# Extra, unread TensorE products ahead of two Householder rows and of the maxima's transposition in each round

## The diff under test

A function `idle_products(n)` is added to TensorE's list. It takes the bank that the next `fill` will take, without taking it from the ring, waits until it is drained, and makes n products of 128 x 128 weights (`spread`, group 0) with 128 x 512 columns (all of `spread`), in fp32r, into that bank. Nobody reads them; the bank is overwritten by the next fill. It is called with n = 5 at places 1 and 4 of `beside` ahead of a Householder row (rounds 0 to 10), and ahead of `max_rows` in each of the 24 rounds with attention.

```diff
+            def idle_products(n):
+
+                b = ring.next % 8
+                wait(pe, ring.drained[b], ring.n[b])
+                for _ in range(n):
+                    mm(ring.banks[b][:, 0:4 * P], lhsT=spread[:, 0, :], rhs=spread[:, :, :].rearrange("p g q -> p (g q)"),
+                       start=True, stop=True)
...
                 k, j, w = steps_at(r, i)
                 entries_pe(r, i)
                 if k is not None:
+                    if i in (1, 4):
+                        idle_products(5)
                     householder(k)
...
                 if t is not None:
+                    idle_products(5)
                     max_rows(t)
                     beside(r, 2)
```

## The program it belongs to

```python
def block(x, c, ...):                       # blocks 0 and 1; 16 heads of 18
    m0, m1, m2, m3, m4, m5 = split(silu(c) @ W_ada + b_ada, 6)
    h = layernorm(x) * (1 + m1) + m0
    x = x + m2 * attention(h)               # softmax(q k^T / sqrt(18)) v, projected
    h = layernorm(x) * (1 + m4) + m3
    return x + m5 * (gelu(h @ W1 + b1) @ W2 + b2)     # 288 -> 1152 -> 288
...
def rotation(x, cond, P, W, b):             # block 2
    U, _ = jnp.linalg.qr(P)                 # P is 288 x 64
    A = skew(silu(cond) @ W.T + b)          # 64 x 64 for each sequence
    z = x @ U
    return x + (z @ expm(A) - z) @ U.T
...
# block 3: as blocks 0 and 1, with the MLP of 4 experts, top 2 of a softmax gate
```

## Baseline

| | |
|---|---|
| time, median of 3 runs | 1909.04 us (1902.68 to 1916.56) |
| profiled execution: its time / its span | 1922.27 us / 1920.5 us |
| mean granted TensorE clock | 0.937 |
| TensorE matmul (PE) busy | 1690.9 us, 88% |
| TensorE weight load (PEld) busy | 1450.5 us, 76% |
| VectorE (DVE) / ScalarE (ACT) / GpSimd (POOL) busy | 54% / 45% / 15% |
| chain that ended last | PE 62%, DVE 21%, ACT 9%, issue 6% |

### One profiled run, no edit

How to read it: one execution, slowest core, us unless ns; L and a number is a source line. 1 busy time by engine, 2 the same in 40 slices (tenths; PEclk the granted TensorE clock), 3 DMA queues, 4 the chain that set the end, 5 groups by cost and what they waited for, 6 DMA issues and landing times.

```text
span 1920.5 us, 35133 instructions
## 1 busy us (share of the span) xinstructions
PE 1690.9 (88%) x14072; PEld 1450.5 (76%) x14072; DVE 1045.7 (54%) x2215; ACT 866.8 (45%) x1692; POOL 291.3 (15%) x673
## 2 busy tenths in 40 slices
PE   5987888888888878798888998999998699999999
PEld 4746666676676767677777777777777599999998
DVE  2246656575576576555666765656766434342323
ACT  1154445534544554355554454555445444343332
POOL 2022333334344333300000000000000000000000
PEclk9687999889888988999999989999999899999999
DMA  9200000000010110000001020000001160110001
GB/s 238 87 2 9 8 8 2 8 7 8 1 33 15 36 35 7 8 1 8 8 8 33 25 72 2 20 21 21 21 21 53 31 191 10 44 38 12 17 29 31
DMA packets 40878, 59.00 MB, mean 31 GB/s; under 512 B 5000, under 2 KB 34595, under 8 KB 40720
## 3 DMA queue, kind: packets, MB, share of 16 engines
q1 hardware_dynamic: 40720, 56.77, 10.5%
HBM read 48.88 MB, written 7.48 MB: 29 GB/s over the span
## 4 chain that ended last, share of the span: by engine, by line
PE 62%; DVE 21%; ACT 9%; issue 6%; POOL 1%; DMA 1%; SPq 0%; POOLq 0%; DVEq 0%; ACTq 0%
PE bank L443 22%; PE bank L771 14%; PE bank L745 4%; ACT pT L1378 4%; DVE mx L1756 4%; PE bank L647 3%; PE bank L462 3%; PE bank L716 3%; PE bank L682 2%; DVE inv L1762 2%; PE bank L430 2%; PE bank L701 2%; DVE o_lo L1777 2%; DVE g_lo L1805 1%; DVE o_sb L1774 1%
## 5 line engine op out<-in xcount | busy, mean ns | idle before, releaser
L1805 DVE TENSOR_TENSOR g_lo<-gf,g_hi 128x512 fp32r<-128x512 f32 (+1 forms) x240 | 155.5, 657 | 309.8 <-ACT gf L1392 309.7
L1392 ACT ACTIVATE g_hi<-bank 128x512 fp32r<-128x512 f32 (+1 forms) x240 | 133.6, 557 | 362.5 <-PE bank L443 362.5
L1756 DVE TENSOR_REDUCE mx<-bank 128x2 f32<-128x512 f32 x384 | 243.7, 681 | 51.6 <-PE bank L682 51.6
L1378 ACT ACTIVATE pT<-bank 128x512 f32<-128x512 f32 x384 | 197.2, 616 | 50.3 <-PE bank L701 49.7
L1143 POOL TENSOR_TENSOR rstd<-var_eps,mhalf 128x2 f32<-128x2 f32 x48 | 37.8, 788 | 914.4 <-DVE var_eps L1714 914.4
L771 PE MATMUL bank<-w_hi,g_hi 128*128 128x288 f32 x576 | 174.2, 302 | 0.0
L771 PE MATMUL bank<-w_lo,g_hi 128*128 128x288 f32 x576 | 174.1, 302 | 0.0
L771 PE MATMUL bank<-w_hi,g_lo 128*128 128x288 f32 x576 | 173.7, 302 | 0.0
L1361 ACT ACTIVATE stack_q<-bank 119x512 fp32r<-119x512 f32 x96 | 57.2, 596 | 216.5 <-PE bank L647 216.4
L443 PE MATMUL bank<-h_hi,w_hi 128*128 128x256 f32 x432 | 137.8, 319 | 1.9 <-DVE h_c L1737 1.9
L1392 ACT ACTIVATE gf<-bank 128x512 f32<-128x512 f32 (+1 forms) x240 | 132.9, 554 | 0.0
(11 more groups left out here) (319 smaller groups left out, 4689.3 us busy)
## 6 DMA issues: line engine op xcount, KB each, us to landing
gates<-gate_rows SPq DMA_DIRECT2D x72, 144.0 KB, 3.1
w_raw<-in_L_cond_w SPq DMA_DIRECT2D x3, 1296.0 KB
w_raw<-in_L_cond_w SPq DMA_DIRECT2D x3, 1152.0 KB
x_raw<-in_L_cond_w SPq DMA_DIRECT2D x2, 1296.0 KB
x<-in_x SPq DMA_DIRECT2D x1, 2304.0 KB, 17.2
x_raw<-in_L_cond_w SPq DMA_DIRECT2D x2, 1152.0 KB
out_x<-x SPq DMA_DIRECT2D x8, 288.0 KB, 2.5
wrot<-in_L_cond_W SPq DMA_DIRECT2D x1, 2268.0 KB
```

The costliest lines, as they stand in the source:

```text
L1378: nc.scalar.activation(pT[:, g % 2, h % HG, :], d.t[:, :], ACT.Exp, scale=SCALE).then_inc(d.drained, 1)
L1392: last = nc.scalar.activation(dst[:, 2 * k:2 * k + n, :].rearrange("p m s -> p (m s)"), d.t[:, 0:n * S], ACT.Gelu_apprx_tanh)
L1756: v.tensor_reduce(mx[:, hd, p, :], d.t[:, :].rearrange("p (j s) -> p j s", j=TT), AX.X, ALU.max, negate=True)\
L1805: v.tensor_tensor(lo, f, f32(hi), ALU.subtract).then_inc(g_ready, 1)
```

## Expected

TensorE, busy 88% of the span, was taken to set the end, limited by waits and the clock behind them. Gains of 38 + 13 = 51 us, two thirds counted (34), less 3: 1909 - 31 = 1878 us, between 1856 and 1904.

## On the chip

The edit saved 1.6% of the run time.

The changed kernel took 1881.84 us (median of 4 runs, 1874.47 to 1888.49) against 1909.94 us before (4 runs): the ratio is 0.9837, interval 0.9806 to 0.9869. The medians lie 28 us apart; the ratio stands for 31 us, with an interval of 25 to 37 us. The profiled execution of after took 1878.21 us. That of before, at 1922.27 us, lay 12 us above its own median, so the 44 us between the two spans overstate the gain. How long TensorE ran at half clock varies from run to run: in 19 later runs of the kernel before, the mean granted clock lay between 0.936 and 0.944 and the span between 1900.8 and 1920.6 us. But the clock does not account for all of the 12 us: four of these runs, at 0.936, had spans of 1911.3 to 1912.2 us, shorter than the 1920.5 us of the profiled one at 0.937.

A forecast was written before the change was run, and what follows sets the result against it.

The forecast's parts named there:

- Five products fit into each wait and cost next to nothing: Waits before two Householder rows and the transposition (2.5, 1.7, 1.41 us): five products, some 1.2 us, leave 1.3, 0.5, 0.2 us idle.
- Most falls behind the two rows do not come: TensorE behind Householder rows at places 1 and 4: most clock falls expected not to come, as after 1.4 us waits.
- 12 us behind the first row hold 10 us at half speed, and I take 3.5 of the 5 us they may be worth: Behind the place 1 row, 11 rounds: 3.5 us gained each, 38 us in all, as VectorE and ScalarE limit part.
- Behind the other row I took 10 rounds: Behind the place 4 row: some 3 us at low clock, worth 1.3 us a round, 13 us over 10 rounds.
- Some falls only shift to the next wait: Falls behind the two rows: only two thirds of 51 us counted, 34 us, as some shift to the next wait.
- Subtract 3 us for transpositions and rows that did not wait long enough: Ahead of transpositions and Householder rows with too short a wait: added products cost 3 us in all.
- the sum: Whole kernel: 38 + 13 = 51 us behind the two rows, 34 us counted, 3 us subtracted: 1909 - 31 = 1878 us.
- The slower outcome that I named: Products started at half clock (2.4 us) delay 45 rows and transpositions by about 0.4 us: about 1927 us; over 1% slower: 0.06.
- behind 1.4 us the clock mostly stays: Behind the 1.4 us waits in the trace the clock mostly stays at full; hence most falls behind the rows should not come.

## Looking back

### Why the prediction was right, and where it was off

The main cause of the measured outcome is TensorE's clock behind the two waits for a Householder row. With the products ahead of these rows alone the kernel took 1881.75 us, as with the whole change (1881.84 us); without them, with only those ahead of the transpositions, 1906.82 us, against 1908.8 us before. With all of them cut to 4 columns it took 1912.43 us. The time at half clock in the profiled executions fell from 243 to 120 us. Place 1 and place 4 are the two of six places in a round at which TensorE waited long for VectorE before it could broadcast a Householder row (2.54 and 1.72 us in one round). Within one kernel the same tie shows: the four runs of the changed kernel have spans of 1872.7, 1876.4, 1883.7 and 1886.7 us at mean clocks of 0.972, 0.968, 0.963 and 0.957.

- **"Five products fit into each wait and cost next to nothing": right.** I took 0.23 us for a product of 512 columns, from the 0.13 us between products of 288. Five of them take 1.32 us from the first start to the last end, with 0.40 us for one alone, so (1.32 - 0.40)/4 = 0.23 us apart. The waits that were left are 1.18 and 0.37 us in one round (forecast 1.3 and 0.5), and 0.11 to 0.15 us before 22 of the 24 transpositions (forecast 0.2). The 1.41 us that I took for the wait before a transposition is an average: one was 4.27 us, the others 1.26 to 1.48 us, mostly 1.27, so the five products only just fit. The Trainium skill, "TensorE: Matmul & The Clock Gate", Part 1, states 215.7 ns from start to start for 512 columns at full clock; the 0.23 us here is 7% above it.
- **"Most falls behind the two rows do not come": right.** 10 falls became 1 at place 1, and 8 became none at place 4.
- **"12 us behind the first row hold 10 us at half speed, and I take 3.5 of the 5 us they may be worth": right in kind, too much in count.** Such a long stretch stood behind 7 of the rows at place 1; two others had 3.4 us, one 6.8 us, and the one in round 0 did not wait and had no fall. Behind the other row I took 10 rounds, where 8 had a fall of 3.4 us. So 112 us at half clock stood behind the two rows, which by the forecast's own price (3.5 us for 10 us) is 39 us and not 51. The price held roughly. From the first to the 12th transposition the half-clock time fell by 104 us, worth up to 52 us, and the stretch became 38.4 us shorter, or 0.74 of that; but the profiled execution of before lay 12 us above its median. By the means of all runs (19 later ones of before, span 1909.0 us at clock 0.939; 4 after, 1879.9 us at 0.965) about 100 us less at half clock go with 29 us less, or 0.58, against the 0.70 that I took.
- **"Some falls only shift to the next wait": right, and smaller than the third that I took off for it.** After the change, three falls of 3.4 us stand at the wait of the second pass of scores for VectorE, where there were none, and one of 6.8 us follows a transposition that VectorE held up by 2.33 us even behind the five products: 17 us at half clock, or 6 us of time at the forecast's price, where the third stood for 17 us of time.
- **"Subtract 3 us for transpositions and rows that did not wait long enough": not at the transpositions, and at two rows.** With the products ahead of the transpositions taken out the time moved by 0.1 us, within several us of noise, and the transposition starts 1.55 us after the product in front of it with them and without them. The two rows of round 0 had no wait to fill and come 1.16 and 1.35 us later; whether these 2.5 us lengthen the kernel is not shown.
- **Two thirds of 51 us, 34 us, and 3 us of cost, so 31 us less: the measured gain is 28 us by the medians and 31 us by the ratio, 25 to 37 us.** That it came so near is in part luck. The 51 us were about 12 us too many, as not every row had the fall that was priced, and the third that was taken off, for shifted falls, was too large for these by about as much.
- **The products ahead of the transpositions brought nothing, as the sum had it.** It gave them no gain. Behind the 23 waits of 1.26 to 1.48 us that they fill there were only two falls before, of 3.4 us each, so there was little to win, and alone they brought 0.12%, with an interval that holds zero.

The slower outcome that I named, 1927 us with products started at half clock that outlast their waits, needs the clock to fall nonetheless. It did not in nearly all rounds. Its 45 places also counted too many: 2.4 us of products would still have ended within the wait of 2.54 us at place 1.

One step stood on weaker ground than it seemed. I compared lengths of waits: behind 1.4 us the clock mostly stays, behind 1.7 it falls. As a rough guide this served, but the length of the last wait alone does not decide: the trace before has a row at place 4 that waited 1.74 us (at 323.85 us) with the clock at 1.00 in the 4 us behind it, and other rows that waited 1.72 us and lost 3.4 us.

### What to carry to other kernels

Where TensorE sets the end and waits a microsecond or two for another engine again and again, price not only the wait but the granted clock in the windows behind it: here 1.72 and 2.54 us of waiting were followed by up to 3.4 and 10.2 us at half clock. In this kernel unread products in the wait kept the clock up where they were wide enough to fill most of it, ended before the awaited result, and stood where falls really follow; place them by the falls in the trace and not by the waits. Products into waits without a fall behind them brought nothing and, where they fit, delayed nothing; where there is no wait, as in round 0 here, they delay what follows by their own length.

### What the runs showed of the hardware

- Instructions as such don't hold the clock up. Five products of 4 columns in the wait (five take 0.72 us) left it falling behind 16 of the 19 rows that waited; with five of 512 columns (1.32 to 1.44 us) it fell behind one of them. The Trainium skill, "TensorE: Matmul & The Clock Gate", Part 1, puts it as "the default state is throttled, and activity releases the throttle"; the trace agrees.
- The length of the wait alone does not decide. With the 4-column products 1.06 to 1.12 us of wait were left at place 4, and the clock fell behind 6 of 9 of them; with the 512-column ones 1.18 to 1.23 us were left at place 1 in five rounds, and it fell behind none. With only place 1 filled, it fell behind one of five such waits.
- A fall behind one wait is not independent of what was done half a round earlier. With only place 4 filled, the waits at place 1 were as long as ever (2.56 us), and the half-clock time behind them was 37.4 us, against 85.0, 68.0 and 71.4 us in three traces in which place 4 was not filled or only with 4-column products. The profiled executions are one each, so part of this may be the variation from run to run; the ratio of 0.9902 for place 4 alone, and its mean clock of 0.951 over five runs against 0.938 over eight of before, say that it is not all of it.
- The low stretches behind the Householder rows came in three lengths, 3.4, 6.8 and 10.2 us, and the wait before them does not say which: in the trace before, 1.95 us of waiting were followed by 10.2 us and 2.41 us by 3.4 us.
